# Causal mask of the exponentials as a GpSimd selection, and the maxima's rows copied by VectorE

## What was changed

The products with `mask_kq` are gone from the scores of the second pass. After the last exponential of a key tile, GpSimd sets the entries above the diagonal of the tile's 128 x 128 blocks to zero, for four heads in one `affine_select`, and the product with the values waits for it. GpSimd's other work of a unit (splitting the transposed operands, copying the values, splitting the maxima) stands between these selections in its program. The copy of the transposed maxima from PSUM goes from ScalarE, at the step after `PARTS_STEP`, to VectorE, at `PARTS_STEP`. A semaphore is merged with another in the layer norm ahead.

```diff
@@ -855,14 +855,15 @@
 
     sums = flat(m.psum[:, 4:6, :])
 
-    def split(engine, job):
+    def split(engine, job, thirds=range(3)):
 
         raw, parts, done = m.raw[:, job % 2], m.parts[:, job % 2], m.q_split[job % 2]
-        n = SPLIT_OPS * (job // 2)
-        engine.wait_ge(m.q_raw, 2 * job + 2)
-        if job >= 2:
-            engine.wait_ge(m.q_st[job % 2], 16 * (job // 2))
-        for k in range(3):
+        n = SPLIT_OPS * (job // 2) + 2 * thirds[0]
+        if thirds[0] == 0:
+            engine.wait_ge(m.q_raw, 2 * job + 2)
+            if job >= 2:
+                engine.wait_ge(m.q_st[job % 2], 16 * (job // 2))
+        for k in thirds:
             engine.tensor_copy(parts[:, k], raw).then_inc(done, 1)
             n += 1
             engine.wait_ge(done, n)
@@ -987,6 +988,14 @@
                         n += 1
                         pool.wait_ge(m.m_part, n)
 
+            def select(unit, kt):
+
+                done = [s for s in range(STEPS) if SCORES[s][0] == kt][-1]
+                pool.wait_ge(m.v_exp, STEPS * unit + done + 1)
+                diagonal = m.p[:, 4 * (kt % 2):4 * (kt % 2) + 4, P * kt:P * kt + P]
+                nc.gpsimd.affine_select(diagonal, diagonal, pattern=[[0, 4], [1, P]], compare_op=ALU.is_ge, fill=0.0,
+                                        base=0, channel_multiplier=-1).then_inc(m.v_select, 1)
+
             nc.gpsimd.memset(m.zero[:], 0.0).then_inc(m.a_vg, 1)
             split(nc.gpsimd, 1)
             nc.gpsimd.memset(m.vg[:], 0.0).then_inc(m.a_vg, 1)
@@ -997,11 +1006,14 @@
             values(0)
             parts(0)
             for u in range(U):
-                if u < U - NG:
-                    split(nc.gpsimd, u + NG)
-                if u + 1 < U:
-                    values(u + 1)
-                    parts(u + 1)
+                for kt in range(NQ):
+                    select(u, kt)
+                    if kt < 3 and u < U - NG:
+                        split(nc.gpsimd, u + NG, (kt,))
+                    if kt == 2 and u + 1 < U:
+                        values(u + 1)
+                    if kt == 3 and u + 1 < U:
+                        parts(u + 1)
 
         @block.tensor
         def _(pe):
@@ -1070,26 +1082,19 @@
                     k = m.ks[0:SROWS, unit % 3, j0, P * kt:P * kt + P]
                     for a, z in ((P * kt, 512), (512, N)):
                         last = nc.tensor.matmul(out[:, 0, a - P * kt:z - P * kt], k, m.qs[0:SROWS, unit % 3, j0, a:z],
-                                                start=True, stop=a != P * kt)
-                        if a == P * kt:
-                            last = nc.tensor.matmul(out[:, 0, 0:P], m.ident16[:], m.mask_kq[:, 0, :],
-                                                    start=False, stop=True)
+                                                start=True, stop=True)
                 else:
                     each = 512 // STRIDE[kt]
                     for first in range(0, n, each):
                         for j in range(first, first + each):
-                            nc.tensor.matmul(out[:, j], m.ks[0:SROWS, unit % 3, j0 + j, P * kt:P * kt + P],
-                                             m.qs[0:SROWS, unit % 3, j0 + j, P * kt:N], start=j == first, stop=False,
-                                             skip_group_check=True)
-                        last = nc.tensor.matmul(out[:, first:first + each, 0:P], m.ident16[:],
-                                                m.mask_kq[:, 0:each, :], start=False, stop=True,
-                                                skip_group_check=True)
+                            last = nc.tensor.matmul(out[:, j], m.ks[0:SROWS, unit % 3, j0 + j, P * kt:P * kt + P],
+                                                    m.qs[0:SROWS, unit % 3, j0 + j, P * kt:N], start=j == first,
+                                                    stop=j == first + each - 1, skip_group_check=True)
                 last.then_inc(m.v_s, 1)
 
             def values(unit, kt, piece):
                 a, z = max(512 * piece, P * kt), 512 * piece + 512
-                done = [s for s in range(STEPS) if SCORES[s][0] == kt][-1]
-                pe.wait_ge(m.v_exp, STEPS * unit + done + 1)
+                pe.wait_ge(m.v_select, NQ * unit + kt + 1)
                 if kt == 0 and piece == 0:
                     pe.wait_ge(m.v_vg, unit + 1)
                     if unit:
@@ -1133,7 +1138,7 @@
             for job in range(4):
                 for e in range(2):
                     prepare(job, e)
-            pe.wait_ge(m.a_masks, 2)
+            pe.wait_ge(m.a_masks, 1)
             for unit, i in maxima_at(-1, -1):
                 maximum(unit, i)
             for u in range(-1, U + 1):
@@ -1187,12 +1192,6 @@
                     act.wait_ge(m.o_t, NQ * seq)
                 nc.scalar.copy(m.ot[:, g, :], sums).then_inc(m.v_read, 1)
 
-            def maxima_rows(unit):
-                act.wait_ge(m.m_t, unit + 1)
-                if unit:
-                    act.wait_ge(m.m_in, 64 * unit)
-                nc.scalar.copy(m.mrows[:], bank16(BANK_OF["parts", unit, 0])[0:12, :]).then_inc(m.m_rows, 1)
-
             def turned(q, t):
                 act.wait_ge(m.o_tt, NQ * q + t + 1)
                 if t >= 2:
@@ -1214,8 +1213,6 @@
                         read_sums(u - 1)
                     if step in PREP_STEPS and 0 <= u < U - NG:
                         raw(u + NG, PREP_STEPS.index(step))
-                    if step == PARTS_STEP + 1 and u + 1 < U:
-                        maxima_rows(u + 1)
                     if tile_at(u, step, ON_STEP) is not None:
                         turned(q, tile_at(u, step, ON_STEP))
 
@@ -1234,6 +1231,12 @@
                     low = m.nmax[:, unit % 2, 0, 4:NQ]
                     nc.vector.tensor_tensor(low, low, m.nmax[:, unit % 2, 1, 4:NQ], ALU.min).then_inc(m.m_max, 1)
 
+            def maxima_rows(unit):
+                dve.wait_ge(m.m_t, unit + 1)
+                if unit:
+                    dve.wait_ge(m.m_in, 64 * unit)
+                nc.vector.tensor_copy(m.mrows[:], bank16(BANK_OF["parts", unit, 0])[0:12, :]).then_inc(m.m_rows, 1)
+
             def divide(q, t):
                 dve.wait_ge(m.o_t, NQ * q + t + 1)
                 o = at("turn", q, t).rearrange("p (h e) -> p h e", h=H)
@@ -1259,7 +1262,6 @@
             nc.vector.memset(m.ks[QROWS:SROWS, 0], 1.0).then_inc(m.a_ones, 1)
             dve.wait_ge(m.a_const, 16)
             nc.vector.tensor_copy(m.mask_qk[:], bc(m.masks[:, 0, :], 1, 4)).then_inc(m.a_masks, 1)
-            nc.vector.tensor_copy(m.mask_kq[:], bc(m.masks[:, 1, :], 1, 4)).then_inc(m.a_masks, 1)
             split(nc.vector, 2)
             for unit, i in maxima_at(-1, -1):
                 reduce(unit, i)
@@ -1269,6 +1271,8 @@
                     pieces = maxima_at(u, step)
                     for unit, i in pieces[:1]:
                         reduce(unit, i)
+                    if step == PARTS_STEP and u + 1 < U:
+                        maxima_rows(u + 1)
                     if tile_at(u, step, TURN_STEP) is not None:
                         divide(q, tile_at(u, step, TURN_STEP))
                     if tile_at(u, step, PROJECT_STEP) is not None:
...
@@ -2095,7 +2100,6 @@
             m.wo = sb(stack, "wo", [P, 2, D])
             m.masks = sb(stack, "masks", [P, 2, P])
             m.mask_qk = sb(stack, "mask_qk", [P, 4, P], BF16)
-            m.mask_kq = sb(stack, "mask_kq", [P, 4, P], BF16)
             m.nmax = sb(stack, "nmax", [P, 2, 2, NQ, 4])
             m.mparts = sb(stack, "mparts", [P, NQ, 4, 3], BF16)
             m.mrows = sb(stack, "mrows", [12, N], BF16)
```

More of the change, by code:

```diff
@@ L144, in _ @@
             dve.wait_ge(m.ln_sqrt, 1)
-            nc.vector.reciprocal(m.rstd[:], m.rstd[:]).then_inc(m.ln_done, 1)
+            nc.vector.reciprocal(m.rstd[:], m.rstd[:]).then_inc(m.ln_ready, 1)
 def projections(nc, m):
@@ L1973, in sems @@
             return [whole.enter_context(nc.semaphore(name)) for name in names.split()]
-        m.const_loaded, m.w_split, m.ln_ready, m.ln_sqrt, m.ln_done, m.bn_done = sems(
-            "const_loaded w_split ln_ready ln_sqrt ln_done bn_done")
+        m.const_loaded, m.w_split, m.ln_ready, m.ln_sqrt, m.bn_done = sems(
+            "const_loaded w_split ln_ready ln_sqrt bn_done")
         m.p_xn, m.p_xt, m.p_high, m.p_low, m.p_qk, m.p_rot, m.p_rope, m.p_v = sems(
@@ L1998, in layer @@
         m.v_read, m.v_vg, m.v_exp, m.v_s, m.v_o = sems("v_read v_vg v_exp v_s v_o")
+        m.v_select, = sems("v_select")
         m.o_x, m.o_x1, m.o_st, m.o_n = sems("o_x o_x1 o_st o_n")
```

## The computation

```python
scores = jnp.einsum('bqhd,bkhd->bhqk', q, k) * scale
mask = jnp.tril(jnp.ones((n, n), bool))
scores = jnp.where(mask, scores, -jnp.inf)
attn = jax.nn.softmax(scores, axis=-1)
out = jnp.einsum('bhqk,bkhd->bqhd', attn, v).reshape(b, n, d)
return out @ Wo
```

## The kernel as it stood

| | |
|---|---|
| time, median of 3 runs | 1876.38 us (1874.84 to 1878.24) |
| the profiled execution's own time | 1872.03 us |
| its span | 1870.2 us |
| TensorE busy in the span | 1379.8 us (74%) |
| VectorE | 1133.2 us (61%) |
| ScalarE | 690.9 us (37%) |
| GpSimd | 568.5 us (30%) |
| VectorE, all reductions of the maxima (L1229), x608 | 384.6 us |
| ScalarE, all exponentials (L1181), x352 | 298.8 us |
| granted TensorE clock, mean | 0.8 |

### One profiled run, no edit

The page is one execution under the profiler, slowest core; times in us unless marked ns, Lnnn a source line. Parts: engine busy times, 40 slices in busy tenths (PEclk is TensorE's granted clock), DMA queues, the critical chain, the costliest instruction groups (busy, mean ns, idle before and its releaser), DMA issues. The chain is left out here.

```text
span 1870.2 us, 52619 instructions
## 1 busy us (share of the span) xinstructions
PE 1379.8 (74%) x21826; PEld 930.4 (50%) x21826; DVE 1133.2 (61%) x2177; ACT 690.9 (37%) x1239; POOL 568.5 (30%) x725
## 2 busy tenths in 40 slices
PE   2943355555555438989899988989967799799996
PEld 2831244444444312334443443443356688699975
DVE  5885868465772257666566666766153854455486
ACT  0333433333221122556365545545622211255510
POOL 0735234344453341212123112200001176100075
PEclk9975555555555555999999999999975799799998
DMA  5022000000000099436165243513057243233344
GB/s 114 0 90 92 2 5 4 27 4 27 5 27 4 26 171 296 103 75 117 38 130 109 63 107 65 92 35 63 2 185 248 77 162 124 91 120 120 111 149 131
DMA packets 110402, 159.30 MB, mean 85 GB/s; under 512 B 12774, under 2 KB 84774, under 8 KB 108518
## 3 DMA queue, kind: packets, MB, share of 16 engines
q1 hardware_dynamic: 95264, 131.63, 27.4%
q0 software_dynamic: 6144, 16.79, 2.8%
q10 hardware_dynamic: 8774, 7.64, 1.5%
HBM read 87.72 MB, written 67.90 MB: 83 GB/s over the span
## 5 line engine op out<-in xcount | busy, mean ns | idle before, releaser
L1229 DVE TENSOR_REDUCE nmax<-psum 128x1 f32<-128x512 f32 (+3 forms) x608 | 384.6, 661 | 180.2 <-PE psum L1048 118.8
L1181 ACT ACTIVATE p<-psum 128x1024 f32<-128x1024 f32 (+3 forms) x352 | 298.8, 876 | 281.5 <-PE psum L1072 156.8
L1044 PE MATMUL psum<-ks,qs 96*128 96x512 bf16 (+3 forms) x768 | 226.8, 348 | 47.5 <-DMA ks<-part_dram 17.5
L1044 PEld LDWEIGHTS psum<-ks,qs 96*128 96x128 bf16 x768 | 66.3, 99 | 224.0 <-DVE nmax L1229 139.2
L1098 PE MATMUL psum<-p,vg 128*32 128x512 f32 (+3 forms) x1536 | 161.3, 500 | 0.8 <-ACT p L1181 0.8
L581 ACT COPY wu<-psum 32x512 f32<-32x512 f32 x128 | 73.8, 577 | 233.9 <-PE psum L474 231.6
L1072 PE MATMUL psum<-qs,ks 99*128 99x512 bf16 (+3 forms) x512 | 150.0, 345 | 9.1 <-ACT p L1181 7.8
L1520 PE MATMUL psum<-xt_parts,ws 128*128 128x512 f32 x576 | 148.7, 409 | 2.0 <-DVE lg L1760 2.0
L866 POOL CAST parts<-raw 128x1024 bf16<-128x1024 f32 x42 | 45.9, 1094 | 287.6 <-issue 274.5
L1456 POOL DMA_INDIRECT rows<-y_slots,slot x64 | 63.3, 989 | 196.3 <-DMA y_slots<-rows 175.9
L1520 PEld LDWEIGHTS psum<-xt_parts,ws 128*128 128x128 f32 x576 | 109.7, 197 | 25.9 <-DVE lg L1760 2.5
(11 more groups left out here) (207 smaller groups left out, 2741.8 us busy)
## 6 DMA issues: line engine op xcount, KB each, us to landing
part_dram<-parts SPq DMA_DIRECT2D x16, 768.0 KB, 4.0
qs<-part_dram SPq DMA_DIRECT2D x96, 128.0 KB, 4.4
ks<-part_dram SPq DMA_DIRECT2D x96, 128.0 KB, 6.8
x_slots<-zero SPq DMA_DIRECT2D x1, 9088.0 KB, 30.7
rows<-x_slots SPq DMA_DIRECT2D x71, 128.0 KB, 2.1
y_slots<-rows SPq DMA_DIRECT2D x71, 128.0 KB, 1.7
acc<-x_dram SPq DMA_DIRECT2D x16, 512.0 KB, 4.7
x<-in_L_attn_x_dram SPq DMA_DIRECT2D x16, 256.0 KB, 12.6
```

The lines of the kernel that those rows point to most:

```text
L1044: last = nc.tensor.matmul(out[:, j], m.qs[0:QROWS, unit % 3, j0 + j, P * t:P * t + P], m.ks[0:QROWS, unit % 3, j0 + j, a:z], start=j == 0, ...
L1181: nc.scalar.activation(p, score_view(step), ACT.Exp).then_inc(m.v_exp, 1)
L1229: nc.vector.tensor_reduce(m.nmax[:, unit % 2, part, t, j0:j0 + n], at("max", unit, i)[:, 0:n * (z - a)].rearrange("p (i c) -> p i c", i=n) ...
```

## Timing with the edit

The edit cost 1.6% of the run time.

The changed kernel takes 1904.98 us in the median (1900.8 to 1906.09, 4 runs), the kernel before 1876.97 us (4 runs, three of them those given with the profile before). The ratio is 1.0155, with a 95% interval of 1.0127 to 1.0183: 28 us slower. The spans of the two profiles are 1899.0 and 1870.2 us.

The account below looks back on a forecast made before the run. The prediction took TensorE to be the limit in attention. Its terms, 53 + 6 - 25 - 13 = 21 us slower, took 1876.4 to about 1897 us, 8 times in 10 between 1862 and 1922.

Parts of the forecast that it names:

- TensorE stands still at step 15: Attention, before the transposes of the next unit's maxima: TensorE waits 3.5 us per unit, 53 us slower in 15 units.
- Without the mask products: Attention, exponentials' pass: TensorE drops 1.9 us per unit, 31 us in 16 units, of which 25 count as gain.
- The copy of the maxima's rows on VectorE: Attention, behind the transposes: removes most of the 13.4 us that products of the maxima waited for ScalarE; 13 us faster.
- The later selections: Attention, last three key tiles: selections lie close ahead of their sums and cost an estimated 6 us more.
- the sum of 21 us: Whole kernel: 53 + 6 - 25 - 13 = 21 us slower, from 1876.4 to about 1897 us.
- The rival: Attention, step 15: stall absorbs TensorE's existing idle time, costs little over 1 us; 1856 us. Faster by over 0.2%: 0.25.

## Review

### Why the prediction was right in sign and near in size, and which of its terms were off

The main cause: GpSimd's program puts the split of the next unit's maxima behind the selection of the fourth key tile, and so behind the exponential of step 15. TensorE, which transposes the split maxima in that very step, stands idle for 3.05 us in each of 15 units (45.7 us), and in 14 of them it then runs at half its clock for 3.4 or 6.8 us. With the split moved ahead of that selection, and nothing else, the kernel took 1840.48 us, 2.1% less than the kernel before; as it was timed it took 1.55% more. From first to last exponential the order costs 659.0 - 586.6 = 72.4 us, and it outweighs gains of 36.

Point by point:

- *TensorE stands still at step 15 for exponential, selection, split and hand-overs, 3.5 us, 53 us in all.* The chain is as forecast, at 3.05 us: from its start to the next operation's the selection takes 0.59 us and not the estimated 0.9, and the three hand-overs take 0.25 us together and not 0.4. The Trainium skill, page "PSUM — Partial Sum Buffer", section "Engine vs sequencer instructions", calls GpSimd's queue strict first in, first out; the trace agrees, as the split's first operation starts 0.59 us after the selection does in the unit shown, and the whole split ends ahead of the scores of step 15 when the program has it earlier. But by the order alone the term measured 72.4 us. Idle time ahead of the transposes is 41 of them (45.7, less the 4.3 that stay with the split moved ahead).
- *The slower products behind the idle time were missing from the sum.* They are the other 31 us: against the kernel with the split moved ahead, TensorE is busy for 31 to 33 us more from first to last exponential, with the same products (28 of them have no record in the faster kernel's trace, hence the two bounds). The idle time is followed by the lower clock in 14 of the 15 units, 68 us in all; with the split moved ahead there is none behind the first 3 us of attention. Units in which it lasted 3.4 us take 38.4 us, units with 6.8 us 39.75: a further 3.4 us at the lower level cost 1.4. With the wait alone put into the kernel before, the same follows: 57.3 us more, 36.7 of them idle, and 85 us at the lower clock behind 12 of the 15 waits. The Trainium skill, page "TensorE: Matmul & The Clock Gate", section "Terms", prices such time at its length times one minus the ratio of the clocks. By that an estimate for the changed kernel is 68 x 0.5 = 34 us, and the trace's 31 to 33 us of added busy time come close to it.
- *Without the mask products 31 us of TensorE's columns go, of which 25 count.* This step failed, in that it took TensorE's busy share of some 92% to mean that most of the columns (25 us of 31) are on the path. Left out of the kernel before, with nothing in their place, the mask products gave 18 us by the times (12 to 24) and 14 from first to last exponential: TensorE was busy for 27 us less there, but idle for 12 to 13 us more, 7 of them in waits for VectorE's reductions of the maxima.
- *The copy of the maxima's rows on VectorE takes away most of the 13.4 us in which TensorE waited for ScalarE's copy.* The mechanism was right and the size was half: done alone it gave 26 us by the times (20 to 33) and 23.5 from first to last exponential. The 13.4 were idle time of TensorE as its modelled ends show it, ahead of one group of products. From start to start the gap was 1.45 us in the unit looked at, where the recorded idle time is 1.22, and an ordinary unit became 1.4 us shorter; units with the projection waited 1.8 us for the copy at other instructions, and became 2.3 us shorter on average.
- *The later selections, close ahead of their products with the values, cost 6 us more.* They cost hardly anything, if the gains add: from first to last exponential the two measured alone make 37.4 us, and the kernel with both, with all selections and with the split moved ahead gains 35.9. By the times the difference is within the intervals.

That the sum of 21 us came near the measured 28 is luck in good part. A stall that was 19 us too small met with 6 us for later selections that weren't there and with 7 us that came back behind attention; and of the two gains one was 11 us too large and the other 10 too small (25 + 13 against 13.9 + 23.5). Nothing shows that the 7 us belong to the change: the part behind the last exponential's start took 505.8 us in the profile of the changed kernel and 510.5 to 512.5 us in those of the kernel before and of the four experiments, and the other three runs of the changed kernel were 3.5 to 5.3 us longer than the profiled one. The rival, that TensorE's idle time in a unit of the kernel before would move into the stall, didn't happen: that idle time lies in other steps, and the lengths of steps 0 to 14 of an ordinary unit changed by less than 0.4 us together.

### What to carry to other kernels

When work is added to an engine with time to spare, look at what stands behind it in that engine's program and who waits for that: an operation of 0.64 us, once in each of 15 units, cost 72 us by its place and next to nothing one place later. Price an idle time of the limiting engine not by its length alone, but with the slower clock that the profile shows behind it. And test the gains of a change one at a time, since a loss of this kind can hide a kernel that is 2% faster than the one before.

### What the runs showed of the hardware that was not expected

Around an idle time of 3.05 us between full stretches TensorE's clock fell to half in 14 of 15 units, and around one of 2.45 us in 12 of 15; a product of 128 columns then takes 0.11 us from start to start (840.64 to 840.75) and not 0.06. GpSimd's selection of 128 x 512 in place takes 0.64 us, about as long as its copy of as many elements (0.62). The copy of 12 x 1024 from PSUM takes 0.68 us on VectorE and 0.98 on ScalarE.
